# Gated delta-rule recurrence: the gate's projection in the second half of a round, half of k's projection ahead of the first crossing

**Profiler page.** How to read it: one execution, slowest core, us unless ns; L and a number is a source line. 1 busy time by engine, 2 the same in 40 slices (tenths; PEclk the granted TensorE clock), 3 DMA queues, 4 the chain that set the end, 5 groups by cost and what they waited for, 6 DMA issues and landing times. The chain is left out here.

```text
span 3907.8 us, 126216 instructions
## 1 busy us (share of the span) xinstructions
PE 3194.9 (82%) x53441; PEld 2377.5 (61%) x53441; DVE 2965.5 (76%) x6600; ACT 2040.0 (52%) x4394; POOL 2182.6 (56%) x2735
## 2 busy tenths in 40 slices
PE   3678888887888888788888854759999899898989
PEld 2556666665666666666666644636666567656765
DVE  4488888888888888888888882058888788847884
ACT  2334444444444444444444423338887699728982
POOL 1367776767767677776767663431101188508860
PEclk7889999999999999999999975879999999999999
DMA  2111111111101111110111104100000012101111
GB/s 74 31 40 41 29 50 33 44 40 39 43 29 49 34 42 41 36 47 27 45 32 40 37 27 135 44 22 2 2 2 2 20 29 45 32 19 28 40 37 27
DMA packets 155957, 140.03 MB, mean 36 GB/s; under 512 B 64976, under 2 KB 108236, under 8 KB 155138
## 3 DMA queue, kind: packets, MB, share of 16 engines
q1 hardware_dynamic: 153090, 129.25, 12.0%
q0 software_dynamic: 2304, 2.71, 0.2%
HBM read 96.12 MB, written 16.82 MB: 29 GB/s over the span
## 5 line engine op out<-in xcount | busy, mean ns | idle before, releaser
L1235 DVE TENSOR_TENSOR a_tmp<-a_h,banks 128x128 f32<-128x128 f32 (+6 forms) x896 | 436.0, 487 | 29.9 <-DVE a_h L1212 0.2
L1241 DVE TENSOR_REDUCE a_h<-a_tmp 128x64 f32<-128x128 f32 (+6 forms) x896 | 432.2, 482 | 8.8
L940 POOL TENSOR_TENSOR a_st<-a_st,a_ab 128x512 f32<-128x512 f32 x256 | 322.1, 1280 | 0.0
L694 PE MATMUL banks<-a_wt,a_kt 32*64 32x64 f32 x8192 | 163.1, 258 | 145.8 <-DVE a_wt L1278 141.1
L552 PE MATMUL banks<-a_xseg,a_w_q 128*128 128x128 f32 x2048 | 247.0, 277 | 38.9 <-ACT a_kq L766 36.1
L2105 ACT ACTIVATE c_s<-c_s,c_low 128x384 f32<-128x384 f32 (+1 forms) x512 | 266.3, 579 | 19.1 <-DVE c_low L2049 13.7
L694 PEld LDWEIGHTS banks<-a_wt,a_kt 32*64 32x64 f32 x8192 | 153.6, 166 | 198.2 <-DVE a_wt L1278 169.8
L552 PEld LDWEIGHTS banks<-a_xseg,a_w_q 128*128 128x128 f32 x2048 | 234.3, 191 | 48.3 <-ACT a_kq L766 41.7
L2049 DVE CUSTOM_DVE_ANT_0 c_s<-banks,c_band 128x384 f32<-128x384 f32 (+1 forms) x512 | 245.5, 517 | 23.6 <-PE banks L1974 23.6
L552 PE MATMUL banks<-a_xseg,a_w_k 128*128 128x128 f32 x2048 | 241.5, 277 | 21.4 <-DMA a_xseg<-xn 18.4
L2150 POOL TENSOR_TENSOR c_qm<-c_qT,c_heads 128x512 f32<-128x512 f32 x32 | 33.3, 1040 | 396.3 <-PE banks L1974 395.9
(11 more groups left out here) (318 smaller groups left out, 8888.8 us busy)
## 6 DMA issues: line engine op xcount, KB each, us to landing
a_ab<-decays SPq DMA_DIRECT2D x512, 128.0 KB, 3.0
d_Vs<-d_V SPq DMA_DIRECT2D x128, 128.0 KB, 2.3
sent<-k_nothing SPq DMA_DIRECT2D x40, 64.5 KB, 2.3
b_xe<-sent SPq DMA_DIRECT2D x8, 322.5 KB, 3.4
a_xseg<-xn SPq DMA_DIRECT2D x32, 70.0 KB, 2.5
a_xrow<-in_L_attn_x SPq DMA_DIRECT2D x128, 16.0 KB, 1.8
x<-a_xrow SPq DMA_DIRECT2D x128, 16.0 KB, 1.6
back<-k_nothing SPq DMA_DIRECT2D x32, 64.0 KB, 1.6
```

The costliest lines, as they stand in the source:

```text
L694: t = e.matmul(self.ubank(bi)[par * DK:(par + 1) * DK, ct * DK:(ct + 1) * DK], self.Kt[rows, k0:k0 + DK], self.Wt[rows, x:x + 2, :].rearra ...
L940: e.tensor_tensor(sv, sv, self.ab[:, 8 * n:8 * n + 8, :], ALU.mult).then_inc(*self.s_decay.at((g, n)))
L1235: e.tensor_tensor(prod, both, gram, ALU.mult).then_inc(*step.at((g, t, "product")))
L1241: e.tensor_reduce(self.results(ch, t), prod, AX.X, ALU.add).then_inc(*step.at((g, t, "w")))
```

**Starting point.**

| | before |
|---|---|
| median of 3 runs | 3909.24 us (3908.29 to 3912.09) |
| profiled execution, its span | 3907.8 us |
| TensorE busy (PE) | 3194.9 us (82%) |
| VectorE busy (DVE) | 2965.5 us (76%) |
| ScalarE busy (ACT) | 2040.0 us (52%) |
| GpSimd busy (POOL) | 2182.6 us (56%) |
| 1500 to 1600 us, in the recurrence | PE 80.30, DVE 86.73, ACT 47.13, POOL 75.67 of 100 us |

**Task.**

```python
q = _causal_dwconv_silu(x @ Wq.T, qcw, qcb).reshape(Bb, Tt, H, DK)
k = _causal_dwconv_silu(x @ Wk.T, kcw, kcb).reshape(Bb, Tt, H, DK) * SCALE
v = _causal_dwconv_silu(x @ Wv.T, vcw, vcb).reshape(Bb, Tt, H, DV)
a = jax.nn.sigmoid(x @ Wa.T + ba).reshape(Bb, Tt, H, DV)
beta = jax.nn.sigmoid(x @ Wb.T + bb)

def step(S, inp):
    qt, kt, vt, at, bt = inp
    err = jnp.einsum('bhij,bhj->bhi', S, kt) - vt
    S = at[..., None] * S - bt[..., None, None] * (err[..., None] * kt[:, :, None, :])
    o = jnp.einsum('bhij,bhj->bhi', S, qt)
    return (S, o)
_, o = lax.scan(step, S0, xs)
...
mu = o.mean(-1, keepdims=True)
var = ((o - mu) ** 2).mean(-1, keepdims=True)
o = (o - mu) / jnp.sqrt(var + EPS) * ln_w + ln_b
g = jax.nn.sigmoid(x @ Wg.T).reshape(Bb, Tt, H, DV)
o = (o * g).reshape(Bb, Tt, H * DV)
return o @ Wo.T
```

**Patch.** In TensorE's and ScalarE's lists the two halves of the gate's projection (`pe_gate`, `act_gate`) leave the first half of a round, where they were done for the segment two rounds back, and are done for the segment one round back, ahead of the second state product (`pe_U(s, 1)`) and behind the carry. The values are still used in the round after by GpSimd. The first half of the next k's projection moves ahead of the first crossing on TensorE, and on ScalarE ahead of the square of the centred output. Only the last segment's gate is left in the tail.

```diff
--- before.py
+++ after.py
@@ -716,16 +716,13 @@
             for n in range(2):
                 if older >= 0:
                     self.pe_turn(e, q, older, n)
-            for n in range(2):
-                if older >= 0:
-                    self.pe_gate(e, q, older, n)
             if more:
                 for half in range(2):
                     self.pe_project_rows(e, q, "a", nxt, half)
+                self.pe_project(e, q, "k", nxt, 0)
             self.pe_cross(e, q, s, 0)
             if more:
-                for half in range(2):
-                    self.pe_project(e, q, "k", nxt, half)
+                self.pe_project(e, q, "k", nxt, 1)
                 self.pe_project(e, q, "q", nxt, 0)
             self.pe_carry(e, q, g)
             self.pe_U(e, q, s, 0)
@@ -744,6 +741,9 @@
                 for half in range(2):
                     self.pe_project_rows(e, q, "v", nxt, half)
             self.pe_carry(e, q, g)
+            if old >= 0:
+                for n in range(2):
+                    self.pe_gate(e, q, old, n)
             self.pe_U(e, q, s, 1)
         for s in (self.nseg - 2, self.nseg - 1):
             if s == self.nseg - 1:
@@ -752,8 +752,9 @@
             if s >= 0:
                 for n in range(2):
                     self.pe_turn(e, q, s, n)
-                self.pe_gate(e, q, s, 0)
-                self.pe_gate(e, q, s, 1)
+                if s == self.nseg - 1:
+                    self.pe_gate(e, q, s, 0)
+                    self.pe_gate(e, q, s, 1)
                 self.pe_out(e, q, s)
 
 
@@ -890,16 +891,14 @@
             if older >= 0:
                 for n in range(2):
                     self.act_affine(e, q, older, n)
-                for n in range(2):
-                    self.act_gate(e, q, older, n)
             if more:
                 for half in range(2):
                     self.act_project_rows(e, q, "a", nxt, half)
+                self.act_project(e, q, "k", nxt, 0)
             if old >= 0:
                 self.act_square(e, q, old)
             if more:
-                for half in range(2):
-                    self.act_project(e, q, "k", nxt, half)
+                self.act_project(e, q, "k", nxt, 1)
                 self.act_project(e, q, "q", nxt, 0)
             self.act_state(e, q, g)
             self.act_gram_bank(e, q, g + 1)
@@ -916,6 +915,9 @@
                 self.act_cross_gram(e, q, nxt)
                 for half in range(2):
                     self.act_project_rows(e, q, "v", nxt, half)
+            if old >= 0:
+                for n in range(2):
+                    self.act_gate(e, q, old, n)
             self.act_state(e, q, g + 1)
             if more:
                 self.act_gram_bank(e, q, g + 2)
@@ -927,8 +929,9 @@
             if s >= 0:
                 for n in range(2):
                     self.act_affine(e, q, s, n)
-                self.act_gate(e, q, s, 0)
-                self.act_gate(e, q, s, 1)
+                if s == self.nseg - 1:
+                    self.act_gate(e, q, s, 0)
+                    self.act_gate(e, q, s, 1)
                 self.act_out(e, q, s)
```

**After the run.** Run time stayed within half a per cent, down by 0.39%.

| | before | changed |
|---|---|---|
| median | 3912.07 us (14 runs, 3906.8 to 3918.93) | 3895.56 us (14 runs, 3887.74 to 3909.26) |
| profiled execution, its span | 3907.8 us | 3903.7 us |

The ratio is 0.9961, 95% interval 0.9952 to 0.9971: faster by 0.4%, 16.5 us by the medians, or 0.53 us in each of the 31 rounds that have a next one. The forecast was 35 us. The profiled execution of the changed kernel is one of its longer ones, so the rounds in the trace show less than the medians do: 68.49 us a round before, 68.24 after.

What follows compares the result with a forecast made beforehand. It took VectorE's chain, with its waits for TensorE, to bound the recurrence. Per round 1.0 + 0.2 - 0.1 = 1.1 us gained, over 31 rounds 34 us, gave 3874 us, range 3830 to 3912.

Steps and rivals of the forecast that it cites:

- The first crossing: Ahead of it on TensorE, 3.7 us of k replace 2.3 of gates, against 1.53 us slack; 0.1 us lost.
- The second product: Second half: gates fill TensorE's 4.06 us gap, leaving 1.7 idle; product near full clock, 1.0 us a round gained.
- The first product: First half: TensorE, 1.5 us late, no longer is, but idles over 2 us at possibly low clock; net 0.2 gained.
- The forecast's own warning: Second gap still drops the clock, first product's low clock drags P: 0.6 us more a round, 3928 us; slower 0.15.

**Why the prediction was wrong: it came out faster, by half of what was forecast.**

The forecast was 3874 us against 3909, a gain of 35 us (its sum, 1.1 us in each of 31 rounds, gives 34); measured were 3895.56 against 3912.07, a gain of 16.5 us. The direction was right, and VectorE's chain with its waits for TensorE was the right place to look. The terms of the sum were not. (A round has two halves, each with a crossing, a state product that VectorE adds to the state, and a P behind it; "first" and "second" say which half.)

**The main cause of what was measured.** The change removes 0.37 and 0.40 us a round of VectorE's waits at the two adds to the state, and 0.35 at the second crossing, but makes the first crossing 0.73 us dearer, because half of k's projection ends after the crossing's operand is ready; and the low clock is not avoided but runs through both products now. The time at the low clock rose from 9.1 to 13.7 us a round. For the clock, runs show it: with the gap ahead of the first product filled by repeated matmuls, that product took 2.00 us instead of 3.13 and the kernel 3874.62 us, 0.9922 of the kernel before where the change alone gives 0.9961. With the gaps ahead of both products filled, it took 3863.09 us, 0.9881 of the kernel before. For the first crossing, runs show what half of k's does there. With the gates moved, k's half left behind the crossing and the gap filled by repeated matmuls, the crossing started 0.15 us after its operand and VectorE waited 2.42 us for it; in the changed kernel, with k's half ahead, these are 0.97 and 3.04 us. With k's half ahead and the gates left in place they are 3.69 and 5.76 us.

**The first crossing: the step that failed most.** The forecast set 1.53 us of slack against 1.4 us of added work and booked 0.1 us lost. The 1.53 us came from one round. Over 29 rounds the slack of the kernel before is 0.52 us in the mean, and six rounds had none. With 1.4 us more work against it the crossing should start some 0.9 us after its operand, and it starts 0.97 us after it (0.27 before). VectorE's wait for it went from 2.31 to 3.04 us, seven times the booked loss, 0.73 us a round or 23 us in all.

**The second product: sized too high.** The forecast was that it runs at or near the full clock with the gates in its gap, 1.0 us a round gained. The two gates run back to back there in 1.95 us, and 2.27 us of idleness are left, not 1.7. The product went from 3.13 to 2.78 us, with a granted clock of 0.56 in the round that was read, so 1.2 GHz for most of it. The wait at the add fell by 0.40 us, and the wait for P behind it rose by 0.26. A crossing that kept its 2.07 us behind 1.53 us of idleness said nothing on a gap of 2.3 us. Over all the runs the product took 2.61 to 3.13 us in the mean behind 2.3 us of idleness or more, 2.1 us behind 1.5, and 2.0 to 2.1 us behind 1.2 us or less. The Trainium skill, "TensorE: Matmul & The Clock Gate", section "HAM oscillation — how this bites in real kernels", tells of a loop whose waits throttle TensorE again in every turn; the trace agrees, with 61 falls of the clock in 29 rounds of the changed kernel, against 38 before.

**A gain at the second product is given back, which the sum did not have.** In the kernel before with only its second gap filled, that product took 2.12 us instead of 3.13 and VectorE's wait at the add fell by 1.14 us, and yet the kernel took 3906.3 us, a ratio of 0.9991 (0.9982 to 1.0001). The wait for P rose by 0.68 us: P's matmuls stand still in their middle, 1.06 us a round instead of 0.24. No engine holds them there: from each of the 459 such stops in the eight traces to the next it is a multiple of 256 TensorE instructions, and each ended 1.2 to 1.7 us after a packet of 16384 bytes had come in on the queue that brings instructions. By that TensorE is out of instructions there, though no run changed their supply. From 400 to 2200 us the stops sum to 46 us in the kernel before, to 26 us in the changed one, where both products run at the low clock, and to 71 us with the second product at the full clock. So even a full 1.0 us at this add would have brought far less.

**The first product: the mechanism as forecast, the gain larger.** The forecast was that TensorE is no longer late (1.53 us before, 0.05 after), that it idles over 2 us there (3.77) and falls to the low clock (product 1.99 to 3.13 us), net 0.2 us gained. The add and the P behind it gained 0.37 and 0.11 us, 0.48 together. Behind the slower product the P hardly stood still in its middle any more (0.67 us a round before, 0.04 after), which the sum did not have. Nor did it have the 0.35 us at the second crossing: TensorE comes there 0.56 us sooner after that P, 0.34 of it because the grams on the way stood still for 0.46 us a round before and for 0.12 after.

**The forecast's own warning.** Its strongest way to the other side, that the second gap still drops the clock while the first product falls to it too, is what happened to the clock. Its price, 3928 us, did not: TensorE was no longer late at the first product, and VectorE's waits for the two P changed by -0.11 and +0.26 us a round only.

**The place of the gates was not free, which the forecast did not see.** It put nothing on what the gates do ahead of the first crossing, where they keep TensorE busy. With the gates alone moved and k left behind, the kernel took 3932.73 us, 0.6% slower than before: TensorE idles 3.0 us ahead of the crossing, which takes 3.48 us instead of 2.07. With that gap filled by repeated matmuls it took 3900.31 us. And with half of k's alone moved it took 3973.0 us, since the crossing then is 3.7 us late. The two moves need each other: k's half fills the gap that the gates leave, and is 0.8 us too long for it (the crossing starts 0.97 us after its operand, and 0.15 with the gates alone moved).

**What stays open.** Why the blocks of instructions come too late is not shown, and no run took these stops away. Nor did a run take away the loss at the first crossing by itself, with all else of the change in place. The profiled execution of the changed kernel took 3905.55 us, 10 us over its median, and these 10 us are in no trace. In the two profiles the recurrence is 8.0 us shorter (its last state product ends at 2333.97 us instead of 2341.98) and the later layers, which the change doesn't touch, are 3.9 us longer. So the waits sum to 0.3 us a round, as the two recurrences do, where the medians say 0.5.

**What to carry to other kernels.**

Slack ahead of a wait has to be read over many rounds: a timeline of one round showed 1.53 us where the mean of 29 was 0.52. Work that is moved out of a gap in TensorE's list can slow what follows it in VectorE's chain, so for each move count the idleness it leaves as well as the one it fills, and look at the granted clock of the instruction behind both. Repeating a few matmuls whose result is the same is a cheap test of how much the clock costs in one gap, before real work is moved there; it also shows how much of the gain the next wait takes back. Where a group of small matmuls stands still and waits for nothing, count TensorE's instructions from one such stop to the next: if they are always a multiple of the same number, that points to the supply of instructions, and making the group before it faster may not bring its full time.

**What the runs showed of the hardware.**

A state product of 128 matmuls took 2.0 to 2.1 us in the mean behind 1.5 us of TensorE idleness or less, 2.6 to 2.8 us behind 2.3 us, and 3.1 us behind 3.8 to 4.0 us. These are means: behind 2.3 us some took 2.0 us and some 3.35. The first crossing took 2.07 us in the mean behind 0.5 us, 2.30 us behind 1.3 us (0.17 of it in stops of the kind told below) and 3.48 us behind 3.0 us. The kernel with more TensorE work was the faster one in three of four tries: 32 us for 2.1 us more work a round ahead of the crossing, 15 to 21 us for 2.8 us more ahead of the first product, 31 us for 4.7 us more in both gaps. In the fourth, 2.8 us more in the second gap of the kernel before, the time stayed the same. The Trainium skill, "TensorE: Matmul & The Clock Gate", section "What's actually happening", calls the throttled state the default and says that activity releases it; by that, matmuls repeated in a gap keep the throttle off, and these runs agree: with both gaps filled the time at the low clock was 4.8 us a round, against 13.7.

Not expected either: with the second product at the full clock, the P behind it stood still for 1.1 to 1.3 us a round in its middle, against 0.24 us in the kernel before. All 459 stops of this kind from 400 to 2200 us in the eight traces stand a multiple of 256 TensorE instructions apart, matmuls and weight loads together, and end 2.2 to 3.1 us after the start of a 16384-byte packet on the instruction queue. At the full clock these kernels' small matmuls use 256 instructions up in 2.0 us.
